# Two expert FFNs in one megakernel: VectorE's work of a three-tile turn in another order

## Chip, core and metric

One core of one Trainium2 chip runs the whole program in one launch. The metric is device time in microseconds (us), the median over runs of the same kernel on the same inputs. Engines are named as the profile names them: PE is TensorE, DVE VectorE, ACT ScalarE, POOL GpSimd, SP the engine that mostly issues transfers; "DVEq" or "SPq" is that engine's sequencer.

## What is computed

A model block in four parts, each added to a residual: linear attention, a mixture-of-experts FFN, softmax attention, and the same FFN again, on 4 x 1024 tokens of 128 numbers. The change touches only the FFN, which is, for each token row `x`:

```python
xn = (x - mu) * rsqrt(var + EPS) * ln_g + ln_b
abel = gelu(xn @ abel_w + abel_b)
tw, ti = top_k(xn @ gate_w_moe + gate_b_moe, 2)     # 2 of 8 experts
tw = softmax(tw)
h  = gelu(einsum('bsd,edf->besf', xn, w1) + b1)     # 512 hidden
eo = einsum('besf,efd->besd', h, w2) + b2
moe = einsum('besd,bse->bsd', eo, wdense)           # weighted sum of the two
nonabel = moe @ rot
g = sigmoid(concat([abel, nonabel]) @ mix_w + mix_b)
out = residual + abel * (1 - g) + nonabel * g
```

## The kernel before

Only the two chosen experts of a token are computed. A routing stage scatters each normalised row, twice, into a DRAM table `routed` that is sorted by expert, and pads each expert's part to whole tiles of 256 rows. At most 39 tiles arise (NTILES), so the expert stage is a fixed loop of 13 turns of three tiles (DEPTH = 3, tile `k` = 0, 1, 2 of turn `i`), run once in each FFN. All five engines run their own copy of that loop and meet by semaphores:

- **SP** (`sync`, lines 1068 to 1098): `load` reads the tile's expert number and row from tables in SBUF into registers (lines 1069, 1070) and issues two transfers, the tile's rows `XG` (1071) and its expert's first weights `WT1` (1072). `following(i, k)` loads tile `k` of the next turn into the same buffers once they are free: TensorE has transposed the rows (`turned`), VectorE has read places and weights out of them (`where`), and ScalarE has made the hidden layer (`hevac`). `stored(i, k)` waits until both scatters of a result have landed and then raises `back[k]` (line 1076). SP's order in a turn is following 0, stored 1 of the turn before, following 1, stored 2 of the turn before, following 2, stored 0.
- **TensorE** (`tensor`, line 1308 on) transposes a tile (1333), multiplies by the first weights (`first`, 1340) and, after ScalarE's Gelu, by the second (`second`, 1350), whose result stands in one of two PSUM banks. Its order in a turn is transposition 1, first 0, transposition 2, first 1, second 0, first 2, second 1, transposition 0 of the next turn, second 2. `second(i, 2)` needs VectorE to have read result 0 (`yread`).
- **ScalarE** (`scalar`) copies the transposed tile out (1147) and makes the hidden layer (1188).
- **VectorE** (`vector`) has two steps for each tile. `place(i, k)`: each loaded row carries, beside its 128 numbers, for each expert its place in the result table and its weight. VectorE multiplies by the expert's one-hot row (1234), reduces (1236) to `DTF`, place and weight of each row, and copies the place to an integer tile `DTI` (1238). The copy waits for `back[k]`, since the scatters of the turn before read `DTI`; it raises `where`. `result(i, k)` waits for the second product, reads the expert number into a register (1244), adds the bias (1245), weights (1249), multiplies by the mixing vector (1250) and reduces (1251) into `YG`, and raises `ready`. In the first 8 turns (PIECES) it also does the residual sums of four token tiles: `X + AB` (1268), `AB * mixa` (1269) and its reduction (1270).
- **GpSimd** (`gpsimd`) waits for `ready` and `where` and scatters the tile's result rows in two indirect transfers to the DRAM table `placed` (1122).

`st` is an instruction that is followed by a wait for itself; `pass_wait` is a bare increment that lets two waits stand one behind the other. Behind the 13 turns SP loads `placed` back (1108), and VectorE combines. The order of work on VectorE is written out by hand in `tiles(i)`:

```python
place(i, 0); place(i, 1); result(i, 0)
place(i, 2); result(i, 1); result(i, 2)
```

Of the kernel before, what the change touches and what calls it, by code (L numbers as in the profile page):

```python
# [8 lines left out]
ALU = mybir.AluOpType  # L9
ACT = mybir.ActivationFunctionType  # L10
AX = mybir.AxisListType
# [12 lines left out]
EXPERTS, DF = 8, 512  # L24
# [5 lines left out]
DEPTH = 3  # L30
# [88 lines left out]
def build(nc, I, out):  # L119
    SL = [float(x) for x in alibi_slopes()]  # L120
    ctx = ExitStack()
    with ctx:
        def sem(name):
            return ctx.enter_context(nc.semaphore(name))

        def sb(name, shape, dt=F32, scope=ctx):
            return scope.enter_context(nc.sbuf_tensor(name, shape, dt))
# [64 lines left out]
        v_steps = Steps(sem("vector_steps"))  # L192
# [4 lines left out]
        def pass_wait(e):  # L197

            e.sem_inc(passed, 1)
# [81 lines left out]
        def size_of(g):  # L281
            return unit_of(g)[2] - unit_of(g)[1]
# [519 lines left out]
        EI = sb("EI", [P, NTILES], I32, ff)  # L802
# [7 lines left out]
        DT = sb("DT", [P, 2, 2, EXPERTS], scope=ff)  # L810
        DTF = sb("DTF", [P, DEPTH, 2, 2], scope=ff)
        DTI = sb("DTI", [P, DEPTH, 2], I32, ff)
# [197 lines left out]
        class Ffn:  # L1010
# [100 lines left out]
            def gpsimd(self, e):  # L1111
                e.wait_ge(self.begin, 1)
                for g in self.routes:
                    scatter(e, g)
                with e.Fori(0, NTILES // DEPTH) as i:
                    for k in range(DEPTH):
                        self.ready.wait(e, i, k)
                        pass_wait(e)
                        self.where.wait(e, i, k)
                        pass_wait(e)  # L1120
                        for a in range(2):
                            e.indirect_dma_start(out=placed, out_offset=bass.IndirectOffsetOnAxis(ap=DTI[:, k, a:a + 1], axis=0),  # L1122
                                                 in_=YG[:, k, a, :], in_offset=None).then_inc(self.dma_back[k].sem, 16)
# [67 lines left out]
            def vector(self, e):  # L1191
                for g in (self.yread, self.where, self.ready):
                    g.prime(e)
                self.route(e)

                def st(ins):
                    v_steps.chain(e, ins)

                def of(n, width):
                    return tab[:, n:n + width]  # L1200
                total = BASE[:, size_of(self.routes[-1]), :]
                e.tensor_copy(BI[:, :], total).then_inc(self.ends.sem, 1)
                st(e.tensor_tensor(BASE[:, 0, :], total, of(T_BASE, EXPERTS), ALU.subtract))
                st(e.tensor_tensor(NEED[:, :, :], BASE[:, 0, :].unsqueeze(2).to_broadcast([P, EXPERTS, MAXT]),
                                   of(T_FULL, MAXT).unsqueeze(1).to_broadcast([P, EXPERTS, MAXT]), ALU.is_gt))
                st(e.tensor_reduce(BASE[:, 1, :], NEED[:, :, :], AX.X, ALU.add))
                st(e.memset(CUM[:, 0:1], 0.0))
                for x in range(EXPERTS):
                    st(e.tensor_tensor(CUM[:, x + 1:x + 2], CUM[:, x:x + 1], BASE[:, 1, x:x + 1], ALU.add))
                st(e.scalar_tensor_tensor(out=START[:, :], in0=CUM[:, :], scalar=-float(TILE), in1=of(T_BASE, EXPERTS + 1), op0=ALU.mult, op1=ALU.add))  # L1210
                number = of(T_TILE, NTILES)
                st(e.tensor_tensor(HOT8[:, :, :], number.unsqueeze(2).to_broadcast([P, NTILES, EXPERTS]),
                                   CUM[:, 1:EXPERTS + 1].unsqueeze(1).to_broadcast([P, NTILES, EXPERTS]), ALU.is_ge))
                st(e.tensor_reduce(EJ[:, :], HOT8[:, :, :], AX.X, ALU.add))
                st(e.tensor_tensor(HOT[:, :, :], EJ[:, :].unsqueeze(2).to_broadcast([P, NTILES, EXPERTS + 1]),
                                   of(T_NAME, EXPERTS + 1).unsqueeze(1).to_broadcast([P, NTILES, EXPERTS + 1]), ALU.is_equal))
                st(e.tensor_tensor(HOT[:, :, :], HOT[:, :, :], START[:, :].unsqueeze(1).to_broadcast([P, NTILES, EXPERTS + 1]), ALU.mult))
                st(e.tensor_reduce(RJ[:, :], HOT[:, :, :], AX.X, ALU.add))
                st(e.scalar_tensor_tensor(out=RJ[:, :], in0=number, scalar=float(TILE), in1=RJ[:, :], op0=ALU.mult, op1=ALU.add))
                st(e.tensor_scalar(EJ[:, :], EJ[:, :], float(EXPERTS - 1), None, ALU.min))  # L1220
                st(e.tensor_tensor(HOT8[:, :, :], EJ[:, :].unsqueeze(2).to_broadcast([P, NTILES, EXPERTS]),
                                   of(T_NAME, EXPERTS).unsqueeze(1).to_broadcast([P, NTILES, EXPERTS]), ALU.is_equal))
                st(e.tensor_copy(EI[:, :], EJ[:, :]))
                e.tensor_copy(RI[:, :], RJ[:, :]).then_inc(self.tiles.sem, 1)

                self.b2bank.wait(e, 2)
                e.tensor_copy(b2all[:, :, :].rearrange("p x n -> p (x n)"), pairC[:, :]).then_inc(self.b2read.sem, 1)
                self.b2read.wait(e, 1)
                st(e.memset(YG[:, :, :, P:OW], 0.0))

                def place(i, k):

                    self.load[k].wait(e, i, 0)
                    st(e.tensor_tensor(DT[:, :, :, :], XG[:, k, :, P:ROW].rearrange("p a (c x) -> p a c x", c=2),
                                       HOT8[:, bass.ds(i * DEPTH + k, 1), :].unsqueeze(1).to_broadcast([P, 2, 2, EXPERTS]), ALU.mult))
                    st(e.tensor_reduce(DTF[:, k, :, :], DT[:, :, :, :], AX.X, ALU.add))
                    self.back[k].wait(e, i, -1)
                    e.tensor_copy(DTI[:, k, :], DTF[:, k, :, 0]).then_inc(self.where.sem, 1)  # L1238
                    self.where.wait(e, i, k)

                def result(i, k):
                    self.yjob.wait(e, i, k)
                    pass_wait(e)
                    x = e.value_load(EI[0:1, bass.ds(i * DEPTH + k, 1)], min_val=0, max_val=EXPERTS - 1)  # L1244
                    e.tensor_tensor(YT[:, :, :], bank[6 + k % 2][:, 0:TILE].rearrange("p (a n) -> p a n", n=P),  # L1245
                                    b2all[:, bass.ds(x, 1), :].to_broadcast([P, 2, P]), ALU.add).then_inc(self.yread.sem, 1)
                    self.yread.wait(e, i, k)
                    y = YG[:, k, :, 0:P]
                    st(e.tensor_tensor(y, YT[:, :, :], DTF[:, k, :, 1].unsqueeze(2).to_broadcast([P, 2, P]), ALU.mult))  # L1249
                    st(e.tensor_tensor(YT[:, :, :], y, mixn[:, None, :].to_broadcast([P, 2, P]), ALU.mult))  # L1250
                    e.tensor_reduce(YG[:, k, :, P], YT[:, :, :], AX.X, ALU.add).then_inc(self.ready.sem, 1)  # L1251
                    self.ready.wait(e, i, k)

                def tiles(i):
                    place(i, 0)
                    place(i, 1)
                    result(i, 0)
                    place(i, 2)
                    result(i, 1)
                    result(i, 2)  # L1260
                PER = 4 * DEPTH
                PIECES = NT // GROUP
                e.wait_ge(r_kept, self.base + self.count)
                with e.Fori(0, PIECES) as i:
                    v_steps.loop(i, PER + 3)
                    tiles(i)
                    ts = bass.ds(i * GROUP, GROUP)
                    v_steps.add(e.tensor_tensor(X[:, ts, :], X[:, ts, :], AB[:, ts, :], ALU.add))
                    st(e.tensor_tensor(TMP[:, :, :], AB[:, ts, :], mixa[:, None, :].to_broadcast([P, GROUP, P]), ALU.mult))
                    st(e.tensor_reduce(ZA[:, ts], TMP[:, :, :], AX.X, ALU.add))  # L1270
                v_steps.end(PIECES)
                with e.Fori(0, NTILES // DEPTH - PIECES) as i:
                    v_steps.loop(i, PER)
                    tiles(i + PIECES)
                v_steps.end(NTILES // DEPTH - PIECES)

            def sum_experts(self, e, i):
# [923 lines left out]
```

## Time and profile before

| | |
|---|---|
| median of 3 runs | 1487.45 us (1487.41 to 1488.38) |
| profiled execution, its own time | 1482.03 us |
| its span, first to last instruction | 1479.8 us |
| PE busy | 1129.8 us (76%) |
| DVE busy | 802.9 us (54%) |
| ACT busy | 760.2 us (51%) |
| POOL busy | 408.7 us (28%) |
| TensorE's granted clock, mean | 0.900 of full speed |

Busy time counts an engine's own instructions; register loads, branches, semaphores and the issuing of transfers are not in it. A timeline row gives start, duration, engine, line, operation, output and input, and in brackets how long the engine stood idle before it and what released it; a row can merge several instructions of one line, counted behind the x. A row of the chain of work gives start, duration and what the chain passed through. A row of waits gives who waited, for whom, and total, number and longest wait.

### The profile page before, as it was taken

Reading aid. Unit: us, or ns where it says so; the run is one execution under the profiler, and the core shown is the slowest. Engines: PE = TensorE matmul, PEld = TensorE weight load, DVE = VectorE, ACT = ScalarE, POOL = GpSimd, SP = SyncE. Lnnn points to the kernel's source line nnn. Section 1 sums busy time; section 2 is a strip of 40 time slices with the busy share of each in tenths; the row PEclk is TensorE's granted clock in tenths of the full one; section 3 lists DMA queues with packets and bytes.
Section 4 is the critical chain, followed back from the end, with each engine's and each line's share of the span. In section 5 each row is a group of like instructions: output and inputs, shape, how many; then the busy total and the mean of one; then the engine's idle time right before and its main releaser. Section 6 shows DMA issues by size and latency. Waiting matters only on the chain. (4 is left out here: it accounts for less than half of the span.)

```text
span 1479.8 us, 26560 instructions
## 1 busy us (share of the span) xinstructions
PE 1129.8 (76%) x8300; PEld 663.4 (45%) x8301; DVE 802.9 (54%) x2401; ACT 760.2 (51%) x1150; POOL 408.7 (28%) x389
## 2 busy tenths in 40 slices
PE   3998877772778784369899989998999854787880
PEld 2565545561667674123233223322333223676770
DVE  2777768664355544666335535553554543555546
ACT  2232221214344342068799878987899882443440
POOL 2222362644244343210001102210220522343441
PEclk9999999875899998679999999999999986999995
DMA  6010000115332333521300220023000143323325
GB/s 219 2 46 1 9 25 5 50 69 206 103 104 94 100 120 124 175 79 61 141 3 1 100 103 18 17 100 103 21 13 1 35 155 108 104 94 100 116 97 183
DMA packets 79624, 118.55 MB, mean 80 GB/s; under 512 B 13952, under 2 KB 53664, under 8 KB 78560
## 3 DMA queue, kind: packets, MB, share of 16 engines
q1 hardware_dynamic: 65784, 90.19, 18.0%
q0 software_dynamic: 9088, 20.00, 4.0%
q10 hardware_dynamic: 4648, 7.01, 1.6%
q8 instruction: 61, 1.00, 0.3%
q14 instruction: 43, 0.35, 0.1%
HBM read 59.53 MB, written 42.23 MB: 69 GB/s over the span
## 5 line engine op out<-in xcount | busy, mean ns | idle before, releaser
L1923 PE MATMUL pairC<-EX,V9b 128*9 128x512 f32 x2048 | 275.7, 611 | 4.5 <-DVEq L1845 2.0
L1122 POOL DMA_INDIRECT placed<-YG,DTI x156 | 157.8, 1011 | 273.8 <-DVE DTI L1238 200.0
L1624 ACT ACTIVATE EX<-pairA 128x1024 f32<-128x1024 f32 x171 | 179.1, 1047 | 28.0 <-DVE pairA L1804 16.1
L1624 ACT ACTIVATE EX<-pairB 128x1024 f32<-128x1024 f32 x170 | 178.0, 1047 | 27.0 <-DVE pairB L1804 18.9
L1624 ACT ACTIVATE EX<-pairJ 128x1024 f32<-128x1024 f32 x171 | 179.0, 1047 | 23.8 <-DVE pairJ L1804 12.4
L868 POOL DMA_INDIRECT routed<-XNR,DI x128 | 125.4, 980 | 209.7 <-DVE XNR L1004 174.6
L1350 PE MATMUL pairC<-w2r,HT 128*128 x1248 | 165.4, 289 | 12.9 <-issue 12.4
L1350 PEld LDWEIGHTS pairC<-w2r,HT 128*128 128x128 f32 x1248 | 160.0, 203 | 21.5 <-issue 18.8
L1147 ACT ACTIVATE XGT<-pairJ,lnbT,lngT 128x256 f32<-128x256 f32 x78 | 43.9, 563 | 196.5 <-PE pairJ L1333 196.3
L1188 ACT ACTIVATE HT<-pairA,WT 128x256 f32<-128x256 f32 x208 | 85.2, 470 | 60.8 <-PE pairA L1340 60.5
L1333 PE MATMUL pairJ<-ident,XG 128*128 128x128 f32 x156 | 35.2, 310 | 92.3 <-DMA WT<-W 92.3
L1340 PE MATMUL pairA<-XGT,WT 128*128 128x256 f32 x416 | 103.3, 393 | 0.0
L1245 DVE TENSOR_TENSOR YT<-pairC,b2all 128x256 f32<-128x256 f32 x78 | 33.1, 424 | 103.0 <-issue 54.4
L1340 PEld LDWEIGHTS pairA<-XGT,WT 128*128 128x128 f32 x416 | 78.2, 198 | 9.3
L1333 PEld LDWEIGHTS pairJ<-ident,XG 128*128 128x128 f32 x156 | 18.1, 150 | 112.0 <-DMA WT<-W 67.8
L1911 PE MATMUL pairJ<-QB,KAb 32*128 32x512 f32 (+3 forms) x256 | 53.0, 410 | 13.9 <-DMA QB<-MXT 7.4
L628 DVE TENSOR_TENSOR PA<-pairJ,maskT 128x512 f32<-128x512 f32 x64 | 41.1, 683 | 34.2 <-PE pairA L704 33.9
L1911 PE MATMUL pairA<-QB,KAb 32*128 32x512 f32 (+3 forms) x258 | 53.7, 411 | 6.9 <-DVE MX L1792 5.3
L1923 PEld LDWEIGHTS pairC<-EX,V9b 128*9 128x9 f32 x2048 | 30.6, 88 | 60.9 <-issue 39.5
L1911 PE MATMUL pairB<-QB,KAb 32*128 32x512 f32 (+3 forms) x254 | 52.3, 407 | 6.8 <-DVE MX L1792 5.4
L857 POOL TENSOR_TENSOR RR<-VAR,half 128x8 f32<-128x8 f32 (+1 forms) x11 | 24.5, 2229 | 119.1 <-DVEq L887 119.1
L1911 PE MATMUL pairB<-QB,KBb 32*128 32x512 f32 (+3 forms) x214 | 46.7, 432 | 6.3 <-ACT EX L1624 6.2
(360 smaller groups left out, 2068.5 us busy)
## 6 DMA issues: line engine op xcount, KB each, us to landing
WT<-W SPq DMA_DIRECT2D x78, 258.0 KB, 2.6
XG<-routed SPq DMA_DIRECT2D x78, 144.0 KB, 2.3
O<-placed SPq DMA_DIRECT2D x8, 1056.0 KB, 9.1
QB<-spreadQ SPq DMA_DIRECT2D x16, 512.0 KB, 5.7
spreadQ<-QS SPq DMA_DIRECT2D x12, 512.0 KB, 5.0
KAb<-spreadK SPq DMA_DIRECT2D x12, 512.0 KB, 5.2
spreadK<-QS SPq DMA_DIRECT2D x9, 512.0 KB, 5.4
W<-in_w_dram SPq DMA_DIRECT2D x2, 2048.0 KB
```

The lines of the kernel that those rows point to most:

```text
L628: e.tensor_tensor(PA[:, T % 2, s, :], bank[s], maskT[:, R * s:R * s + R, :].rearrange("p h n -> p (h n)"), ALU.mult).then_inc(a_masked, 1)
L868: e.indirect_dma_start(out=routed, out_offset=bass.IndirectOffsetOnAxis(ap=places_of(g)[:, t, x:x + 1], axis=0), in_=rows_of(g)[:, t, :], ...
L1122: e.indirect_dma_start(out=placed, out_offset=bass.IndirectOffsetOnAxis(ap=DTI[:, k, a:a + 1], axis=0), in_=YG[:, k, a, :], in_offset=None ...
L1147: e.activation(XGT[:, k, :], bank[k % 2][:, 0:TILE], ACT.Identity, bias=lnbT[:, 0:1], scale=lngT[:, 0:1]).then_inc(self.xt.sem, 1)
L1188: e.activation(HT[:, k, c, :], pairs[k % 2][:, c * TILE:(c + 1) * TILE], ACT.Gelu, bias=WT1[:, k, DF + c:DF + c + 1]).then_inc(self.hevac. ...
L1245: e.tensor_tensor(YT[:, :, :], bank[6 + k % 2][:, 0:TILE].rearrange("p (a n) -> p a n", n=P), b2all[:, bass.ds(x, 1), :].to_broadcast([P, ...
L1333: last = e.transpose(bank[k % 2][:, a * P:(a + 1) * P], XG[:, k, a, 0:P], ident[:, :])
L1340: e.matmul(pairs[k % 2][:, c * TILE:(c + 1) * TILE], WT1[:, k, c * P:(c + 1) * P], XGT[:, k, :], start=True, stop=True).then_inc(self.hjob ...
L1350: last = e.matmul(y, HT[:, k, c, a * P:(a + 1) * P], w2r[:, bass.ds(x * FC + c, 1), :].rearrange("p a n -> p (a n)"), start=(c == 0), stop ...
L1624: e.activation(EX[:, N % 6, :], pairs3[N % 3][:, :], ACT.Exp).then_inc(b_exp, 1)
L1911: last = e.matmul(pairs3[N % 3][:, 512 * x + a - lo:512 * x + z - lo], m[rows, s, g * P:(g + 1) * P], QB[i % 2][rows, s, a:z], start=True, ...
L1923: last = e.matmul(bank[6 + U % 2][PART * r:PART * r + D + 1, :], VB[:, i % 2, g, R * s + r, :], EX[:, (2 * T + r // 2) % 6, 512 * (r % 2): ...
```

## The change

VectorE's order in a turn becomes: the three expert numbers into registers, the three places, the residual sums where the turn has some, the three results. The copy to `DTI` moves from `place` to `result`, behind the first addition, and takes the wait for `back[k]` with it. `where` is now raised by the reduction to `DTF`, so SP learns earlier, within a tile, that the rows are read out. GpSimd no longer waits for `where`: the copy now stands before `ready` on VectorE. SP, TensorE and ScalarE keep their orders.

```diff
                         self.ready.wait(e, i, k)
                         pass_wait(e)
-                        self.where.wait(e, i, k)
-                        pass_wait(e)
...
-                    st(e.tensor_reduce(DTF[:, k, :, :], DT[:, :, :, :], AX.X, ALU.add))
-                    self.back[k].wait(e, i, -1)
-                    e.tensor_copy(DTI[:, k, :], DTF[:, k, :, 0]).then_inc(self.where.sem, 1)
+                    e.tensor_reduce(DTF[:, k, :, :], DT[:, :, :, :], AX.X, ALU.add).then_inc(self.where.sem, 1)
                     self.where.wait(e, i, k)
 
-                def result(i, k):
+                def result(i, k, x):
                     self.yjob.wait(e, i, k)
                     pass_wait(e)
-                    x = e.value_load(EI[0:1, bass.ds(i * DEPTH + k, 1)], min_val=0, max_val=EXPERTS - 1)
                     e.tensor_tensor(YT[:, :, :], bank[6 + k % 2][:, 0:TILE].rearrange("p (a n) -> p a n", n=P),
                                     b2all[:, bass.ds(x, 1), :].to_broadcast([P, 2, P]), ALU.add).then_inc(self.yread.sem, 1)
+                    self.back[k].wait(e, i, -1)
+                    pass_wait(e)
+                    v_steps.add(e.tensor_copy(DTI[:, k, :], DTF[:, k, :, 0]))
                     self.yread.wait(e, i, k)
...
-                def tiles(i):
-                    place(i, 0)
-                    place(i, 1)
-                    result(i, 0)
-                    place(i, 2)
-                    result(i, 1)
-                    result(i, 2)
+                def places(i):
+                    xs = [e.value_load(EI[0:1, bass.ds(i * DEPTH + k, 1)], min_val=0, max_val=EXPERTS - 1) for k in range(DEPTH)]
+                    for k in range(DEPTH):
+                        place(i, k)
+                    return xs
+
+                def results(i, xs):
+                    for k in range(DEPTH):
+                        result(i, k, xs[k])
...
                     v_steps.loop(i, PER + 3)
-                    tiles(i)
+                    xs = places(i)
...
                     st(e.tensor_reduce(ZA[:, ts], TMP[:, :, :], AX.X, ALU.add))
+                    results(i, xs)
...
-                    tiles(i + PIECES)
+                    results(i + PIECES, places(i + PIECES))
```

On VectorE, a turn of the second loop (without residual sums) began before with two places and the first result. `f_tile_stored` is the semaphore of `back`, `f_places_ready` that of `where`, `f_expert_done` that of the second product, `EI` the table of expert numbers:

```order
L1234 ISA [waits f_tile_loaded0]
L1234 TENSOR_TENSOR DT<-XG,HOT 128x32
L1236 TENSOR_REDUCE DTF<-DT 128x4 [waits vector_steps]
L1238 CAST DTI<-DTF 128x2 [waits f_tile_stored0,vector_steps]
L1234 ISA [waits f_tile_loaded1,f_places_ready]
L1234 TENSOR_TENSOR DT<-XG,HOT 128x32
L1236 TENSOR_REDUCE DTF<-DT 128x4 [waits vector_steps]
L1238 CAST DTI<-DTF 128x2 [waits f_tile_stored1,vector_steps]
L1244 ISA [waits f_places_ready,f_expert_done]
L1244 TENSOR_LOAD EI
L1244 ISA x2
```

The same turn begins now with the three register loads (line 1253 of the changed kernel):

```order
L1253 TENSOR_LOAD EI
L1253 ISA x3
L1253 TENSOR_LOAD EI
L1253 ISA x3
L1253 TENSOR_LOAD EI
L1253 ISA x2
L1232 ISA [waits f_tile_loaded0]
L1232 TENSOR_TENSOR DT<-XG,HOT 128x32
L1234 TENSOR_REDUCE DTF<-DT 128x4 [waits vector_steps]
L1232 ISA [waits f_tile_loaded1,f_places_ready]
```

The loads have moved to the head of the turn, and the copies and their waits for stored scatters are gone from the places. They stand in the results, here the first one of the same turn:

```order
L1240 ISA [waits f_places_ready,f_expert_done]
L1240 TENSOR_TENSOR YT<-pairC,b2all 128x256
L1244 CAST DTI<-DTF 128x2 [waits f_tile_stored0]
L1247 TENSOR_TENSOR YG<-YT,DTF 128x2x128 [waits f_expert_read]
L1248 TENSOR_TENSOR YT<-YG,mixn 128x256 [waits vector_steps]
```

The wait for the stored scatter now stands behind the first addition of a result, and the addition waits for no register load.

## Rows read from the trace of the kernel before

**Rows 1.** Waits of VectorE: who waits for whom, total, times, longest.
```profile
DVE DTI L1238 <- SPq L1076: 55.2, 22, 2.6
```

**Rows 2.** Waits of SP's own queue, same columns.
```profile
SPq L1076 <- DMA placed<-YG,DTI: 72.4, 34, 6.1
```

**Rows 3.** Timeline, line 1245: first addition of turns 1, 13; second FFN 1, 9, 13.
```profile
385.97 0.42 DVE L1245 TENSOR_TENSOR YT<-pairC,b2all 128x256 f32<-128x256 f32 x1 [9.22 <-issue]
...
570.85 0.42 DVE L1245 TENSOR_TENSOR YT<-pairC,b2all 128x256 f32<-128x256 f32 x1 [2.30 <-PE pairC L1350]
...
1253.16 0.42 DVE L1245 TENSOR_TENSOR YT<-pairC,b2all 128x256 f32<-128x256 f32 x1 [8.84 <-issue]
...
1383.89 0.42 DVE L1245 TENSOR_TENSOR YT<-pairC,b2all 128x256 f32<-128x256 f32 x1 [1.25 <-issue]
...
1438.33 0.42 DVE L1245 TENSOR_TENSOR YT<-pairC,b2all 128x256 f32<-128x256 f32 x1 [2.30 <-issue]
```

**Rows 4.** Timeline of VectorE around one turn of the second FFN.
```profile
1359.74 0.69 DVE L1268 TENSOR_TENSOR X<-X,AB  x1 [0.18 <-DVE YG L1251]
...
1362.53 0.19 DVE L1234 TENSOR_TENSOR DT<-XG,HOT 128x32 f32<-128x32 f32 x1 [0.67 <-DVE ZA L1270]
...
1363.06 0.17 DVE L1238 CAST DTI<-DTF 128x2 int32<-128x2 f32 x1
1363.39 0.19 DVE L1234 TENSOR_TENSOR DT<-XG,HOT 128x32 f32<-128x32 f32 x1 [0.16 <-DVE DTI L1238]
1363.61 0.19 DVE L1236 TENSOR_REDUCE DTF<-DT 128x4 f32<-128x32 f32 x1
1366.31 0.17 DVE L1238 CAST DTI<-DTF 128x2 int32<-128x2 f32 x1 [2.51 <-SPq L1076]
1367.74 0.42 DVE L1245 TENSOR_TENSOR YT<-pairC,b2all 128x256 f32<-128x256 f32 x1 [1.26 <-issue]
...
1369.11 0.42 DVE L1251 TENSOR_REDUCE YG<-YT 128x2 f32<-128x256 f32 x1
```

**Rows 5.** Timeline of SP: two bare loads, and two loads of the turn above.
```profile
1237.69 0.41 SPq L1071 DMA_DIRECT2D XG<-routed  x1
...
1240.40 0.40 SPq L1071 DMA_DIRECT2D XG<-routed  x1
...
1365.01 0.39 SPq L1071 DMA_DIRECT2D XG<-routed  x1
1365.54 0.50 SPq L1072 DMA_DIRECT2D WT<-W  x1
1368.42 0.39 SPq L1071 DMA_DIRECT2D XG<-routed  x1
```

**Rows 6.** Chain of work: a register load behind a wait; one without, with its surroundings.
```profile
1396.84 0.56 DVEq L1244
...
1403.47 0.05 DVEq L1244
...
1403.56 0.30 DVEq L1244
...
1404.18 0.07 DVEq L1245
```

**Rows 7.** Timeline of TensorE: the first turn's end, second FFN; then the turn above.
```profile
1253.49 1.95 PE L1350 MATMUL pairC<-w2r,HT 128*128 x16
...
1255.82 2.05 PE L1350 MATMUL pairC<-w2r,HT 128*128 x16 [0.17 <-issue]
...
1359.00 0.44 PE L1333 MATMUL pairJ<-ident,XG 128*128 128x128 f32 x2 [1.56 <-DMA WT<-W]
...
1364.52 1.95 PE L1350 MATMUL pairC<-w2r,HT 128*128 x16
1368.08 0.44 PE L1333 MATMUL pairJ<-ident,XG 128*128 128x128 f32 x2 [1.61 <-DMA WT<-W]
```

**Rows 8.** Transfers issued from 1302 to 1335 us: count, median us to landing.
```profile
placed<-YG,DTI POOLq DMA_INDIRECT x12, 2.5
```

## The prediction

> **What bounds the kernel now.** I read four views, in this order. First the waits of VectorE and of SP's own queue: the longest wait on VectorE is the copy of the places (line 1238) held by SP's line 1076, 55.2 us in 22 times, never over 2.6 us [rows 1]; SP itself waits at that line for scatters [rows 2]. Then VectorE's first addition of each turn (line 1245), to count what a turn costs: in the second FFN the first eight turns take 1383.89 - 1253.16 = 130.7 us, 16.34 each, the next four 1438.33 - 1383.89 = 54.4 us; from first to thirteenth turn 185.2 us there and 184.9 us in the first FFN [rows 3]. So these loops hold a quarter of the program, and the change touches nothing else. Third, one turn of VectorE as a timeline: from 1362.53 it runs almost without a gap, except for 2.51 us before the copy at 1366.31, released by SP [rows 4]. Last, what SP and TensorE do around that gap [rows 5, 7].
>
> The gap closes a loop. SP may load the next tile 0 only when VectorE has read out tile 0's places (1363.06); it issues the two transfers at 1365.01 and 1365.54 [rows 5] and only then comes to its mark that tile 1's scatters of the turn before have landed; for that mark VectorE stands. Meanwhile TensorE, 1.61 us idle, waits for that load [rows 7]. The two later loads are in turn held by VectorE's later places: every load is asked for as late as VectorE's order of work allows.
>
> **The change, part by part.**
>
> *The wait for scatters.* It leaves the places, so the 2.5 us go in each of the 22 turns that have it. It comes back before the copy in each result. By then SP must have passed its mark for tile k of the turn before: for tile 2 that is after two loads. I price it at zero because, by the steps below, SP passes that mark some 6 us after the first places are ready (2.3 for the first load, 3.0 for the second, 0.7 to the mark), and the third result begins at 13.2 - 2.0 - 0.67 - 2.13 - 0.41 = 8.0; if SP were 2 us late, the wait would be back (a rival below). GpSimd loses a wait for the places; it waits for the weighted rows anyway, which VectorE now writes after the copy: zero, no other work is needed to hide it.
>
> *The copies* move from the places to the results: 3 x 0.22 us on VectorE (the spacing of such small steps, 1363.39 to 1363.61 [rows 4]) off one place and onto another: zero in VectorE's own sum.
>
> *The register loads.* Each result now reads its expert number into a register just ahead of its addition: from 1403.47 to 1404.18, 0.71 us, of which the load itself 0.30 [rows 6]. Three of them move to the turn's start, ahead of the first place: 3 x 0.71 = 2.13 us. The nearest row on the long side is a load of 0.56 us [rows 6], which makes it 0.97 us each, 2.91 in all; on the short side I let 0.6 each stand, an estimate: the 0.71 less the small gaps between its pieces. I take 0.71, the row without a wait beside it. The Trainium skill, in "DMA: Bandwidth & Descriptors", section "Latency and other measured facts", puts a floor of about 600 ns under such a load. By it three would cost 3 x (0.6 + 0.41) = 3.0 us, VectorE's sum below would be 14.1, and the time that of the first rival. The row's 0.30 us is half that floor, so I go by the row.
>
> *VectorE's own turn, with residual sums.* Sums and return of the loop, 1359.74 to 1362.53: 2.79. Register loads: 2.13. Three places of 0.22 + 0.19 + 0.16 (step, reduction, settling): 1.71. Three results: 0.18 of gap, 1.37 from addition to reduction (1367.74 to 1369.11), 0.42 for the reduction, 0.22 for the copy: 3 x 2.19 = 6.57. Sum 13.2 us [rows 4]. Without sums, less 2.1 us.
>
> *The loop over SP and TensorE.* All three places now come after the last result of the turn before, so the loads follow one another on SP. From the first places to the places two turns later:
> - SP to the second transfer of its first load: 1365.54 - (1363.06 + 0.17) = 2.31 [rows 4, 5].
> - Two more loads. Bare loads stand 1240.40 - 1237.69 = 2.71 apart; in a turn, held up by VectorE, 1368.42 - 1365.01 = 3.41 [rows 5]. I take 3.0, nearer the bare ones since nothing holds SP between them: 6.0 (bounds 5.4 and 6.8).
> - Landing: 1368.08 - 1365.54 = 2.54 [rows 5, 7], 2.6 taken.
> - TensorE from the third tile's transposition through its last product: 1359.00 to 1364.52 is 5.52, and the second product to the end of the third, where no load is missing, 1253.49 to 1255.82 + 2.05, is 4.38 [rows 7]: 9.9.
> - From TensorE's end to VectorE's addition, 0.3, an estimate, a little over the 0.18 us that VectorE stands between its own reduction and the next step [rows 4]; then the last result, 1.37 + 0.42 + 0.22 = 2.0; return of the loop 0.67, register loads 2.13, first place 0.41 [rows 4, 6].
>
> Sum 26.3 us for two turns, 13.2 each. TensorE's own work, 9.9 plus one more transposition and hidden product of about 2 us, is 12 and does not bind. So the two bounds lie on top of each other with sums, and the loop alone holds without: a turn should take about 13.2 in both stretches. Two equal bounds never meet perfectly; I take **13.5 us** for every turn. The bounds give 12.7 (register loads of 0.6 and spacing 2.7) to 14.2 (0.97 each: VectorE's own sum is then 14.0; spacing 3.41).
>
> *The sum.* Twelve periods from the first to the last turn's first addition: the first is longer by 1.2, since the third product of the first turn ends at 1257.87, 5.6 us after a first addition 0.9 us earlier than today's [rows 3, 7], where results back to back take 2 x 2.19 = 4.4 (14.7); six at 13.5 are 81.0; one in which the sums drop out, 13.5 - 2.1 = 11.4; four at 13.5 are 54.0. Together 161.1, against 184.9 and 185.2: 23.8 + 24.1 = 47.9 us. The first addition of each FFN no longer has a register load in front: 0.9 us each, the load and its gaps, 1.8. The tail after the last turn is unchanged. Saved: **50 us**. Against the profiled execution's 1482.0 us that is 1432; the median of the runs stands 5.4 us above it, 0.4%, outside these loops for all I can see, so 1487.45 - 50 = **1437.5 us**. With 12.7 per turn it is 1418 (151.5 per FFN), with 14.2 it is 1454 (169.5).
>
> **The rivals.**
>
> *Register loads at their long price, chance 0.18.* 0.97 us each and three in a row, spacing 3.4, landing slower: 14.2 to 14.5 per turn, VectorE the bound. For it: a load of 0.56 us stands in the rows [rows 6]. Against: it stands right behind a wait, and the three have no wait ahead. The floor that the Trainium skill gives in "DMA: Bandwidth & Descriptors" speaks for this case. Worked out as above, 14.2 makes 169.5 and 14.5 makes 173.1 per FFN: 1454 to 1462 us.
>
> *The wait only moves, chance 0.08.* The change then doesn't do what it says: SP passes its mark too late, and the copy in the third result stands 2.5 us. With sums 13.2 + 2.5 = 15.7, without 13.6. For it: the mark still stands behind two loads on SP. Against: 2 us of slack by the steps above. Per FFN 16.9 + 6 x 15.7 + 13.6 + 4 x 13.6 = 179.1, saved 5.8 + 6.1 + 1.8 = 13.7: 1474 us.
>
> *Scatters between the loads, slower, chance 0.04.* SP's queue is load, mark, load, mark, load. Until now the three loads were spread over VectorE's turn; now a scatter that lands late holds two loads in one go, and the last result's scatters are issued only just before. The longest wait of SP for a scatter is 6.1 us [rows 2]; on every loop it makes 26.3 + 6.1 = 32.4, 16.2 a turn, and 17.4 + 6 x 16.2 + 14.1 + 4 x 16.2 = 193.5 per FFN, 8.3 and 8.6 more than now: 1502 us. It decides from about 31 us for the loop, 4.8 more than mine, where a turn would take 15.6. Against: a scatter lands a median 2.5 us after its issue [rows 8], and SP comes to the second mark 6 us after the places.
>
> **How the numbers follow.** The forecast, 12.7 to 14.1 a turn, has 0.67; 0.03 is left for anything unnamed. The range 1418 to 1462 holds the forecast and the first rival, 0.85, some of it lost beyond the ends; it leaves out the moved wait and the slower case. About 0.2% (3 us) is what a measurement of this kernel can tell from no change. Faster by more than that: forecast, first and second rival, 0.93; within it 0.03, what is unnamed; slower 0.04, the third rival.
>
> **What would show it.** Right: no wait of VectorE for SP's line of marks; turns with sums and without of nearly the same length, 13.2 to 13.8; the three loads on SP about 3 us apart, beginning 2.3 us after the first places; three register loads in some 2.1 us. Wrong: turns with sums still two us longer than those without (VectorE alone binds, the loop does not); VectorE idle before the copy; register loads of 0.9 and more; SP waiting for scatters between loads; or a different part of the program that moved.

## The result, and the profile after

The changed kernel takes 1434.93 us, median of 4 runs (1427.98 to 1439.06), against 1487.43 us for the kernel before on the same chip (4 runs, 1487.15 to 1488.38): ratio 0.9641, 95% interval 0.9603 to 0.968, 52.5 us less. The profiled execution took 1427.98 us (span 1426.1), 7 us under that median; that of before stood 5 us under its own. Own time against own time it is 54.0 us less.

First the waits of VectorE and of SP's own queue after the change, with the same columns as [rows 1, 2]:

```profile
DVE DT L1232 <- issue: 68.7, 24, 3.3
DVE YT L1240 <- PE pairC L1351: 59.4, 59, 3.7
```

```profile
SPq L1076 <- DMA placed<-YG,DTI: 55.7, 26, 7.4
```

The long wait of VectorE for SP's line 1076 is gone from the list. SP still waits there for scatters, 55.7 us in place of 72.4, but VectorE no longer stands behind it. The groups of VectorE's instructions by line (busy time, mean ns of one, idle time before them) say the same of the copy, line 1244 now:

```profile
L1240 DVE TENSOR_TENSOR YT<-pairC,b2all 128x256 f32<-128x256 f32 x78 | 33.1, 424 | 64.6 <-PE pairC L1351 59.4 <-DVE ZA L1270 3.8 <-DVE YG L1249 1.4
...
L1244 DVE CAST DTI<-DTF 128x2 int32<-128x2 f32 x78 | 13.0, 167 | 0.1
```

0.1 us of idle time before 78 copies: the wait did not come back in the results. What VectorE waits for now is TensorE's second product (59.4 us) and, as "issue", the return of the loop with the three register loads (68.7 us in 24 turns, 2.86 each).

The first additions, line 1240 now, answer to [rows 3]: turns 1 and 13 of the first FFN, turns 1, 9 and 13 of the second.

```profile
382.18 0.42 DVE L1240 TENSOR_TENSOR YT<-pairC,b2all 128x256 f32<-128x256 f32 x1 [2.82 <-PE pairC L1351]
...
542.85 0.42 DVE L1240 TENSOR_TENSOR YT<-pairC,b2all 128x256 f32<-128x256 f32 x1 [1.40 <-PE pairC L1351]
...
1224.60 0.42 DVE L1240 TENSOR_TENSOR YT<-pairC,b2all 128x256 f32<-128x256 f32 x1 [3.69 <-PE pairC L1351]
...
1330.88 0.43 DVE L1240 TENSOR_TENSOR YT<-pairC,b2all 128x256 f32<-128x256 f32 x1 [1.05 <-PE pairC L1351]
...
1385.11 0.42 DVE L1240 TENSOR_TENSOR YT<-pairC,b2all 128x256 f32<-128x256 f32 x1 [1.13 <-PE pairC L1351]
```

The twelve periods take 160.7 us in the first FFN and 160.5 in the second, where they took 184.9 and 185.2 [rows 3]: 24.2 + 24.7 = 48.9 us. The rest of the 53.7 us by which the span is shorter: from the copy of the bias table ahead of the first loop to its first addition 1.4 us less (22.77 against 24.15), from turn 13 of the first FFN to the first addition of the second 0.6, the tail 0.5, and 2.4 us ahead of the first loop. The last two, 2.9 us, lie in parts that the change doesn't touch.

One turn with residual sums, as VectorE's timeline, answers to [rows 4]:

```profile
1288.12 0.19 DVE L1232 TENSOR_TENSOR DT<-XG,HOT 128x32 f32<-128x32 f32 x1 [2.78 <-issue]
1288.35 0.19 DVE L1234 TENSOR_REDUCE DTF<-DT 128x4 f32<-128x32 f32 x1
1288.68 0.19 DVE L1232 TENSOR_TENSOR DT<-XG,HOT 128x32 f32<-128x32 f32 x1
...
1292.23 0.42 DVE L1240 TENSOR_TENSOR YT<-pairC,b2all 128x256 f32<-128x256 f32 x1 [0.28 <-DVE ZA L1270]
1292.57 0.16 DVE L1244 CAST DTI<-DTF 128x2 int32<-128x2 f32 x1
1292.69 0.42 DVE L1247 TENSOR_TENSOR YG<-YT,DTF 128x256 f32<-128x256 f32 x1
...
1296.75 0.42 DVE L1240 TENSOR_TENSOR YT<-pairC,b2all 128x256 f32<-128x256 f32 x1 [0.52 <-PE pairC L1351]
...
1301.23 0.19 DVE L1232 TENSOR_TENSOR DT<-XG,HOT 128x32 f32<-128x32 f32 x1 [2.68 <-issue]
```

Two things are to be seen. The copy starts 0.34 us into the addition, and the next step starts 0.46 us after the addition did, the spacing that steps without a copy between them have too (0.47, 1293.14 to 1293.61 in the same timeline): the copy lies beside the addition and costs VectorE nothing. And results still wait for TensorE (0.52 us here).

What sets the turn is in the chain of work that ended last. Here are pieces of it from one turn's first places to those two turns later (start, duration, what):

```profile
1288.35 0.20 DVE DTF L1234
...
1290.81 0.50 SPq L1072
...
1296.95 2.71 DMA WT<-W
1299.71 0.44 PE pairJ L1334 x2
...
1307.69 2.06 PE pairC L1351 x16
...
1309.96 0.06 DVE YT L1240
...
1311.34 0.43 DVE YG L1249
...
1312.17 0.31 DVEq L1253
...
1314.64 0.20 DVE DTF L1234
```

This is the loop that the prediction wrote down. SP's first load to its second transfer 1290.81 - 1288.55 = 2.26 (predicted 2.31), two more loads 6.14 (6.0), landing 2.76 (2.6), TensorE to the end of the last product at 1309.75: 10.04 (9.9), to the addition 0.21 (0.3), the last result 1.81 (2.0), then return of the loop, register loads and first place 3.07 (3.21). Together 26.29 us for two turns, as the first additions at 1292.23 and 1318.52 say too; predicted 26.3.

### The profile page after: what moved, and what is told of

Same layout as the page of the kernel before. It is cut to its first block and busy times, and to the rows that moved or that the text cites. A ratio compares the mean times of both kernels' runs of the same rounds, so it can differ in the third digit from the quotient of the medians.

```text
span 1426.1 us, 26417 instructions
## 1 busy us (share of the span) xinstructions
PE 1115.0 (78%) x8300; PEld 649.9 (46%) x8301; DVE 791.4 (55%) x2401; ACT 760.0 (53%) x1150; POOL 402.4 (28%) x389
## 5 line engine op out<-in xcount | busy, mean ns | idle before, releaser
L1120 POOL DMA_INDIRECT placed<-YG,DTI x156 | 151.5, 971 | 228.5 <-DVE YG L1249 197.7
L1625 ACT ACTIVATE EX<-pairA 128x1024 f32<-128x1024 f32 x171 | 179.0, 1047 | 28.8 <-DVE pairA L1805 16.1
L1625 ACT ACTIVATE EX<-pairJ 128x1024 f32<-128x1024 f32 x171 | 178.9, 1046 | 23.5 <-DVE pairJ L1805 12.3
L1351 PE MATMUL pairC<-w2r,HT 128*128 x1248 | 154.8, 277 | 6.3 <-issue 5.3
L1351 PEld LDWEIGHTS pairC<-w2r,HT 128*128 128x128 f32 x1248 | 149.2, 192 | 15.8 <-issue 13.2
L1232 DVE TENSOR_TENSOR DT<-XG,HOT 128x32 f32<-128x32 f32 x78 | 15.0, 193 | 105.3 <-issue 68.7
L1240 DVE TENSOR_TENSOR YT<-pairC,b2all 128x256 f32<-128x256 f32 x78 | 33.1, 424 | 64.6 <-PE pairC L1351 59.4
```

Of the source, the lines that this page charges most:

```text
L1351: last = e.matmul(y, HT[:, k, c, a * P:(a + 1) * P], w2r[:, bass.ds(x * FC + c, 1), :].rearrange("p a n -> p (a n)"), start=(c == 0), stop ...
L1625: e.activation(EX[:, N % 6, :], pairs3[N % 3][:, :], ACT.Exp).then_inc(b_exp, 1)
```

## The experiments

All kernels ran against the kernel before on the same chip, and each ratio is to that; the quotient of the two medians can differ from it by up to 0.002. "A turn" is the distance of first additions in VectorE's timeline. Diffs are against the changed kernel unless said.

### The two halves of the change

The moved copy and its wait alone, in the old order of places and results:

```diff
-                def result(i, k, x):
+                def result(i, k):
                     self.yjob.wait(e, i, k)
                     pass_wait(e)
+                    x = e.value_load(EI[0:1, bass.ds(i * DEPTH + k, 1)], min_val=0, max_val=EXPERTS - 1)
...
+                def tiles(i):
+                    place(i, 0)
+                    place(i, 1)
+                    result(i, 0)
+                    place(i, 2)
+                    result(i, 1)
+                    result(i, 2)
```

> Only the copy and its wait are moved to the results; places, results, sums and register loads stand in the old order. Loop theory (every turn is set by the way from VectorE's first places over SP's three loads and TensorE back to the next places): taking VectorE's wait for SP out of the places is most of the gain. VectorE's own turn is then 16.34 - 2.51 - 0.66 (three copies that now run beside an addition) = 13.2 us with residual sums, and 13.2 to 14.1 is expected because places 0 and 2 still ask for their loads at different times; 12.3 to 12.9 without sums; 1435 to 1446 us. Rival (the new order brings the gain): 16.3 and 14.0 us a turn as before, 1487 us.

Measured: 1443.33 us, ratio 0.9755 (0.9722 to 0.9787); turns with sums mostly 13.9 to 14.2 (12.9 to 15.4 in all), those without 12.3 to 14.6. The time lies in the expected range and the rival falls, but most turns are at or above the upper end of what was expected for them; why was not followed up. Two thirds of the gain need no new order.

The new order alone, with copy and wait in the places (GpSimd's wait for the places, tried by itself below, is back too):

```diff
-                    e.tensor_reduce(DTF[:, k, :, :], DT[:, :, :, :], AX.X, ALU.add).then_inc(self.where.sem, 1)
+                    st(e.tensor_reduce(DTF[:, k, :, :], DT[:, :, :, :], AX.X, ALU.add))
+                    self.back[k].wait(e, i, -1)
+                    e.tensor_copy(DTI[:, k, :], DTF[:, k, :, 0]).then_inc(self.where.sem, 1)
...
-                    self.back[k].wait(e, i, -1)
-                    pass_wait(e)
-                    v_steps.add(e.tensor_copy(DTI[:, k, :], DTF[:, k, :, 0]))
```

> Only the order is changed (register loads, three places, sums, three results); the copy and its wait for the stored scatter stay in the places. Loop theory: place 1 then waits for SP to have issued load 0, place 2 for load 1, about 2.5 to 2.9 us each, both in front of the sums and all results: 18.4 us a turn with sums, 16.3 without, 1525 to 1540 us, slower than before the change. Rival (the order alone brings the gain): under 1470 us. Rival (order and wait each bring half): about 1460 us.

Measured: 1546.47 us, ratio 1.0438 (1.0403 to 1.0473); turns of 19.6 to 19.9 with sums and 17.1 to 17.3 without. The direction held, the size did not: each turn is about a microsecond longer than expected. The copies, by VectorE's groups:

```profile
L1238 DVE CAST DTI<-DTF 128x2 int32<-128x2 f32 x78 | 13.2, 170 | 114.0 <-SPq L1076 111.7
```

That is twice the 55.2 us of [rows 1]: in the turn looked at, the second and third copy wait 2.48 and 2.56 us. What was missed is on TensorE. Its third product needs result 0 read, which now comes late (a row of TensorE's timeline):

```profile
1305.84 3.78 PE L1352 MATMUL pairC<-w2r,HT 128*128 x16 [5.27 <-issue]
```

TensorE's busy time in two stretches (length, busy, instructions, granted clock, DMA share, GB/s):

```profile
1295.70:1299.40 3.70, 3.70 (x26) 1.00 0.33 109
1305.80:1309.60 3.80, 3.76 (x17) 0.50 0.19 71
```

After 5.27 us of standing still TensorE has the lower of its two clock levels, 1.2 GHz (0.50), and the product takes 3.78 us in place of 1.95 at 2.4 GHz (the product before it, at 1297.47). The third result waits 1.58 us for it, where 0.27 stands between results in any case; 1.3 us less would make this turn 18.5, near the expected 18.4 (an estimate from these rows). So the two halves are worth more together than apart: the order pays only once the copies don't wait.

### Register loads behind the places

```diff
                 def places(i):
-                    xs = [e.value_load(EI[0:1, bass.ds(i * DEPTH + k, 1)], min_val=0, max_val=EXPERTS - 1) for k in range(DEPTH)]
                     for k in range(DEPTH):
                         place(i, k)
+                    xs = [e.value_load(EI[0:1, bass.ds(i * DEPTH + k, 1)], min_val=0, max_val=EXPERTS - 1) for k in range(DEPTH)]
```

> The changed kernel with one edit: the three register loads stand behind the places instead of ahead of them. Loop theory: they leave the two-turn loop of 26.3 us, which becomes 24.2, 12.1 a turn; with sums VectorE's own sum of 12.55 us binds: 12.5 to 12.8 a turn with sums, 11.9 to 12.4 without, 1409 to 1418 us. Rival (VectorE's own sum bound the changed kernel): the loads cost VectorE the same wherever they stand, no change, 13.3 a turn, 1435 us.

Measured: 1413.68 us, ratio 0.9549 (0.9528 to 0.957). As expected. VectorE's timeline, two third additions and the step behind the register loads between them:

```profile
1285.57 0.42 DVE L1240 TENSOR_TENSOR YT<-pairC,b2all 128x256 f32<-128x256 f32 x1 [0.27 <-DVE YG L1249]
...
1291.78 0.69 DVE L1268 TENSOR_TENSOR X<-X,AB  x1 [2.30 <-issue]
...
1298.34 0.42 DVE L1240 TENSOR_TENSOR YT<-pairC,b2all 128x256 f32<-128x256 f32 x1 [0.27 <-DVE YG L1249]
```

With sums a turn is 12.76 us and from the second turn on no result waits for TensorE: VectorE's own work is now the bound. The loads cost it the same as before; what was gained is that they no longer stand in the loop over SP. Turns without sums mostly take 12.2 to 12.4 (11.8 and 13.8 once each).

### SP's register loads first

SP reads the next turn's six numbers ahead of the first load, and its mark for tile 0 moves behind that load; VectorE as in the changed kernel:

```diff
-                def load(tile, k):
+                def numbers(tile):
                     x = e.value_load(EI[0:1, tile], min_val=0, max_val=EXPERTS - 1)
                     row = e.value_load(RI[0:1, tile], min_val=0, max_val=EXPERTS * REGION + SPARE - TILE)
+                    return x, row
...
                 with e.Fori(1, turns - 1) as i:
-                    following(i, 0)
+                    at = all_numbers(i)
+                    following(i, 0, at[0])
+                    stored(i - 1, 0)
                     stored(i - 1, 1)
-                    following(i, 1)
+                    following(i, 1, at[1])
                     stored(i - 1, 2)
-                    following(i, 2)
-                    stored(i, 0)
+                    following(i, 2, at[2])
```

> The changed kernel with one edit on SP: its six register loads of a turn stand at the turn's head instead of inside each load, and the mark of tile 0's scatter moves behind load 0, so that SP has time for them. VectorE and its register loads are untouched. Loop theory: each of SP's three steps in the two-turn loop (2.3, 3.1, 3.1 us) loses about 1.45 us of register loads, the loop falls from 26.3 to some 22 us and no longer binds; VectorE's own sum of 12.6 to 12.8 us binds with sums, TensorE's 11.9 and the one-turn loop of 11.3 to 12.7 without: 12.6 to 13.0 a turn with sums, 11.9 to 12.7 without, 1405 to 1425 us. Rival (SP's share of the loop doesn't matter, VectorE's register loads alone did it): no change, 13.3 and 13.5 a turn, 1435 us.

Measured: 1409.75 us, ratio 0.9496 (0.9465 to 0.9528); 12.69 to 12.73 with sums, mostly 12.0 to 12.6 without. As expected. SP's timeline:

```profile
1292.58 0.38 SPq L1075 DMA_DIRECT2D XG<-routed  x1
...
1294.41 0.38 SPq L1075 DMA_DIRECT2D XG<-routed  x1
...
1296.06 0.38 SPq L1075 DMA_DIRECT2D XG<-routed  x1
```

The first places end at 1292.17, so the first load follows 0.4 us later (1290.28 - 1288.55 = 1.73 in the changed kernel), and the loads stand 1.83 and 1.65 us apart in place of 3.1. The loop became shorter, and again VectorE with 12.7 us stands alone as the bound of a turn with sums.

Both moves together:

> Both edits, VectorE's register loads behind the places and SP's at the head of its turn. Loop theory: with sums VectorE is busy all the time already with the first edit alone, 12.76 us a turn, so nothing is gained there; without sums TensorE's own 11.9 us is left as the bound, 11.9 to 12.2 a turn against 12.3; 1405 to 1413 us, a few us under the first edit alone (1413.7). Rival (the two edits each take their own piece, about 20 us): 1395 us or less.

Measured: 1408.08 us, ratio 0.9497 (0.9474 to 0.9521). The time is as expected and not told apart from SP first alone, but the turns are not: with sums they are 0.3 us longer (13.0, where 12.76 was expected), most of those without 0.6 to 0.8 shorter (11.2 to 11.9, under the 11.9 to 12.2 expected). The two cancel. The 0.3 us stand in VectorE's register loads: the idle time as "issue" ahead of the sums is 2.56 in the turn at 1292 us here, 2.30 with VectorE's loads moved alone; why was not tried. And the 11.9 us taken for TensorE's own work is no floor.

Since the two stretches wanted different orders, one kernel has both: against SP first alone, the loads of VectorE stand behind the places only in turns without sums.

```diff
-                    results(i + PIECES, places(i + PIECES))
+                    places(i + PIECES)
+                    results(i + PIECES, experts(i + PIECES))
```

> SP's register loads first in all turns; on VectorE the three register loads ahead of the places in turns with residual sums, behind them in turns without. If the two stretches are bounded by different things (VectorE's own work of 12.7 us with sums, the loop over TensorE and the results without), the best of each adds up: 12.7 us in turns with sums, 11.4 to 11.9 in those without, where SP first alone had 12.0 to 12.6 there. That is 2.3 + 2.6 us less than SP first alone: 1403 to 1408 us, ratio 0.945 to 0.948. The rival, that the first of the two stretches hands its lead to the second: no different from SP first alone, 1409 to 1411.

Measured: 1405.85 us, ratio 0.9479 (0.9457 to 0.95). With sums 12.7, without mostly 11.5 to 12.0: the best of each adds up turn by turn, though the whole is not told apart from the two above by its interval. It is the lowest time of all kernels tried.

### The residual sums behind the results

```diff
                     xs = places(i)
+                    results(i, xs)
...
                     st(e.tensor_reduce(ZA[:, ts], TMP[:, :, :], AX.X, ALU.add))
-                    results(i, xs)
```

> The changed kernel with one edit: the residual sums stand behind the three results again, as in the kernel before. Loop theory: 2.1 to 2.3 us come between the last result and the next places. The two-turn loop gives 13.2 + 1.1 = 14.3 a turn with sums; a second loop of one turn (first places, load 0, its transposition and the third product, last result, next places: 12.7 us now) gives 15.0; so 14.3 to 15.4 with sums, 13.5 without, 1450 to 1470 us. Rival (VectorE's own sum binds): where the sums stand is the same to it, no change, 1435 us.

Measured: 1481.89 us, ratio 0.9998 (0.9978 to 1.0018). A miss: turns with sums take 15.3 to 17.4 us, mostly 16.1 to 16.9, and the whole gain is gone. TensorE's timeline, first tile of the next turn and the third product:

```profile
1286.08 0.44 PE L1334 MATMUL pairJ<-ident,XG 128*128 128x128 f32 x2 [2.59 <-DMA WT<-W]
1287.23 3.48 PE L1351 MATMUL pairC<-w2r,HT 128*128 x16 [0.71 <-issue]
```

Its stretches, columns as above:

```profile
1287.00:1291.00 4.00, 3.77 (x19) 0.57 0.52 158
1291.00:1295.00 4.00, 3.93 (x20) 1.00 0.33 115
```

There is a second loop, of one turn, which the prediction had not written down and the expectation above put at 15.0 us: the third product stands in TensorE's order behind the transposition of the next turn's first tile, so it needs SP's first load, which needs this turn's first places. In this kernel's rows: first places to the second transfer of that load 2.26, landing 2.46, transposition to the end of the third product 4.63 (1286.08 to 1290.71), to the addition 0.22, the result 1.80, and the sums, the return of the loop, the register loads and the next first places 5.47 (1292.73 to 1298.20): 16.84, where the turn from 1290.93 and its neighbours take 16.8 to 17.1. With the product at 2.05 in place of 3.48 it would be 15.4, the upper end of what was expected. The other turns bear that out. The turns with sums from the second on number fourteen in the two FFNs: three have a third product of 2.05 us, and they take 15.3 to 15.5; eleven have one of 2.67 to 3.62, and they take 16.1 to 17.4. So the missed microsecond and a half is the clock: in the turn above TensorE stands 2.59 us, has 0.57 of its clock in the stretch of the product and 1.00 behind it. In the changed kernel the sums, 2.4 us, lie beside this loop: there the transposition at 1294.03 follows without idle time before it, and the clock from 1287 to 1300 us is 1.00.

That reading was tested with the order of SP from above, which shortens this loop and changes nothing on VectorE:

```diff
                     xs = places(i)
+                    results(i, xs)
...
-                    results(i, xs)
```

(against SP first alone)

> The residual sums behind the three results, as in the run before with that order, and also SP's six register loads at the head of its turn, with the mark for tile 0 behind the first load. My theory of the lost gain (16.6 to 16.9 us a turn): a one-turn loop binds, from the first places over SP's first load (2.26 us), its landing (2.6), the transposition and the third product (1.1 + 3.5 at the lower clock after 2.6 us of idle TensorE) to the third result. With SP's part cut by 1.9 us (2.3 to 0.4), TensorE's idle time falls from 2.6 to about 0.7 us; 16.8 - 1.9 = 14.9 a turn if the third product still takes 3.5 us, and about 13.4 if the clock holds and it takes 2.05. Kernel: 1415 to 1450 us, ratio 0.950 to 0.975. The rival, that the sums behind the results cost by their place on VectorE or by something else than this loop: 15.5 or more in the turns with sums, ratio 0.985 or more.

Measured: 1442.43 us, ratio 0.9719 (0.9692 to 0.9747); turns with sums 14.1 to 15.8. The rival (15.5 or more throughout, ratio 0.985) falls. TensorE's timeline, the same two instructions in three neighbouring turns:

```profile
1268.35 0.44 PE L1341 MATMUL pairJ<-ident,XG 128*128 128x128 f32 x2 [1.40 <-DMA WT<-W]
1269.69 2.90 PE L1358 MATMUL pairC<-w2r,HT 128*128 x16 [0.91 <-issue]
...
1283.59 0.44 PE L1341 MATMUL pairJ<-ident,XG 128*128 128x128 f32 x2 [0.65 <-DMA WT<-W]
1284.80 2.05 PE L1358 MATMUL pairC<-w2r,HT 128*128 x16 [0.77 <-issue]
...
1297.79 0.44 PE L1341 MATMUL pairJ<-ident,XG 128*128 128x128 f32 x2 [1.40 <-DMA WT<-W]
1299.13 2.05 PE L1358 MATMUL pairC<-w2r,HT 128*128 x16 [0.90 <-issue]
```

In the first of them the granted clock around the product was 0.80 (1268.0 to 1272.5), and the product took 2.90; in the other two it was 1.00 (1283.0 to 1286.8, 1297.5 to 1301.2), and the product took 2.05. The three turns take 15.2, 14.3 and 14.3 us. By the sum above, SP's part is 0.95 in place of 2.26 (1281.05 - 1280.10), 1.3 less and not the 1.9 expected: 15.5 with the product of 3.48, 14.1 with that of 2.05. Of the fourteen turns with sums from the second on, the seven with a product of 2.05 take 14.1 to 14.5, six with 2.90 to 3.55 take 15.1 to 15.8, and one with 2.66 takes 14.4. The loop and its two lengths are so shown.

What lowers the clock is not. The idle time just ahead does not decide it: TensorE stood 1.40 us ahead of the transposition and 0.9 us ahead of the product in the first and in the third of these turns, and the products took 2.90 and 2.05. This stays open.

### GpSimd's wait put back

```diff
                         pass_wait(e)
+                        self.where.wait(e, i, k)
+                        pass_wait(e)
                         for a in range(2):
```

> The changed kernel with one part undone: GpSimd waits for the places again, beside the weighted rows. Prediction's step: the part costs and gives nothing, since the places are read out long before the weighted rows are written; 13.1 to 13.5 a turn, 1430 to 1440 us. Rival (the dropped wait let the scatters start earlier): over 1440 us.

Measured: 1429.46 us, ratio 0.9647 (0.9618 to 0.9676), against 0.9641 for the changed kernel: no difference. The median stands 0.5 us under the expected 1430 to 1440, and the rival above 1440 falls. The dropped wait gave nothing, as priced.

## Why the prediction was right, and where not

The forecast case came: 1437.5 predicted, 1434.93 measured; 161.1 per FFN predicted, 160.7 and 160.5 measured. The total is nearer than its parts, and that is luck: the six turns with sums came 1.3 and 1.5 us shorter than their 81.0, the turn in which the sums drop out 0.9 and 1.0 longer. Step by step:

- **The wait for scatters, priced at zero in its new place.** Held: 0.1 us before 78 copies. That the wait was worth taking away by itself is shown by the moved wait alone (0.9755), that it would have cost twice by the order alone (111.7 us of waiting).
- **GpSimd, zero.** Held, by the wait put back.
- **The register loads, 2.13 us for three.** Held: from 1312.17 to the end of their pieces at 1314.27 in the chain is 2.10, each load itself 0.30 to 0.31 there. By the floor of about 600 ns that the Trainium skill gives ("DMA: Bandwidth & Descriptors", section "Latency and other measured facts") each would be twice as long; none of these three is, and the trace does not agree with it. In turns without sums of the second FFN the loads took up to 0.53 and the idle time before the first place was 3.0 to 3.3, where it is 2.7 to 2.8 in the turns with sums shown above.
- **The loop over SP and TensorE, 26.3.** Held in sum and nearly in each term (above). That it is what binds is shown from both sides: less of VectorE's loads in it (0.9549) and less of SP's (0.9496) each shorten the turn to VectorE's own work.
- **The copies, "zero in VectorE's own sum", by 0.22 in each result against 0.22 off each place.** This step failed: in the results the copy lies beside the addition and costs nothing, so VectorE's own turn is 12.7 us, as the two kernels show in which no result waits for TensorE in turns with sums (12.76, 12.7), not 13.2. The three copies were 0.66 of the sum; the gap ahead of an addition, 0.27 in those rows in place of 0.18, takes back 0.27.
- **"The two bounds lie on top of each other", so 13.5 a turn.** Failed with it. With sums the loop alone binds at 13.1, VectorE has 0.4 us to spare, and the measured turns are 13.1 to 13.5 (mean 13.3). The 0.3 us added for bounds that never meet perfectly were too much there, and right by chance without sums: those turns take 13.1 to 14.1, mean 13.6. Longer register loads don't explain that: in the first FFN the idle time before the first place is 2.8 to 3.0 in these turns, and they take as long as in the second. Why they take longer than 13.1 stays open.
- **The turn in which the sums drop out, 11.4.** Missed: 12.3 and 12.4. The drop of 2.1 us supposed that VectorE's work sets that turn; the loop does. The first period, 14.7, was 14.45. The 0.9 us for the first addition of each FFN came as 1.4 and 0.6.
- **The one-turn loop was not written down.** It doesn't bind in the changed kernel, so the sum is untouched. The expectation for the sums behind the results (14.3 to 15.4 a turn) had it, and failed at the clock in it: the third product there was counted at full clock.

The long register loads and the wait that only moves did not come, and SP's scatters between the loads did not either: SP's three loads stand 3.1 us apart in the chain, with no wait for a scatter between them. The median came out 2.6 us under the forecast, of which the traces place 1.0 in the loops; what else differs lies within the 11 us by which the runs of the changed kernel spread. Why they spread more than the 1.2 us of before on that chip was not tried.

## What to carry to other kernels

When a wait is taken out of one engine's order, write down every loop that closes over the other engines, each with its own length in turns, and sum its terms from rows: here the two-turn loop gave 26.3 against 26.29 us, and where the one-turn loop bound, the turns with the product at full clock took 15.3 to 15.5 against 15.4 by its rows. A step that asks for the next load early paid here only once nothing that waits stood ahead of it on its engine: alone, the new order made the kernel 4% slower. Small constant work such as register loads belongs where the loop does not pass, which was worth another 1.0% (VectorE's) or 1.5% (SP's) here. Before work is moved behind the last result of a turn, look what it covered on TensorE: with the sums moved there, TensorE stood idle, and in eleven of fourteen turns the product behind that took 2.67 to 3.62 us in place of 2.05, so that the turn paid a second time.

## What the runs showed of the hardware that was not expected

- A copy of 128x2 with no link to the addition ahead of it on VectorE starts 0.34 us into that addition of 0.42 and leaves the spacing to the next step at 0.46 us. In its old place, between a reduction that it needs and the next place, it did cost: two places began 0.86 us apart there (1362.53 and 1363.39 [rows 4]) and begin 0.56 us apart without it (1288.12 and 1288.68).
- TensorE's clock fell in some turns and not in others that look alike just ahead of it. The third product took 3.78 us at a granted clock of 0.50 (after 5.27 us idle), 3.48 at 0.57 (after 2.59 and 0.71), 2.90 at 0.80 and 2.05 at 1.00 (both after 1.40 and 0.9). In the changed kernel, and with SP's register loads first, all 24 third products of turns 1 to 12 took 2.05. In the kernel before, eight of the 24 took 3.05 to 3.68, yet the turns with sums all took 16.2 to 16.5: there the slower product cost nothing.
